# Earlier weight norms, splits and looks in a linear-attention block with a gated FFN

### Which function is being tuned?

```python
xn = layernorm(x)                                  # x: 4 x 1024 x 512, f32
q, k, v, u = split(xn @ W_qkvu.T, 4)               # 16 heads of 32
q, k = silu(q), silu(k)
for block of 64 tokens:                            # kv: 32 x 32 per head
    o = (q * q_decay) @ kv + ((q @ k.T) * diag_decay) @ v
    kv = block_decay * kv + (k * k_decay).T @ v
o = u * o * rsqrt(mean(o * o) + 1e-6)
x = x + o @ W_out.T
xn = layernorm(x)
h = silu(xn @ gate_w.T * gate_s) * (xn @ up_w.T * up_s)   # 1408 wide
out = x + h @ down_w.T * down_s
```

### Which lines change?

Squares of `u` and `o` stand earlier in ACT's list, and with them the norms on PE and the scale chains on DVE. The high and low parts of `o` are made among the keys, those of gate0 and up0 straight after the queries. Four of the looks (gate0, up0, gate1, up1) are done by ACT as a sum of absolute values, into a scratch tile. In the FFN the squares of down0 and down2 go from steps 4 and 7 to 0 and 3, the highs of gate2 and up2 from 0 and 2 to 2 and 3, the low part and look of down0 from 17 to 15.

```diff
--- before.py
+++ after.py
@@ -120,8 +120,8 @@
 FFN_NORMS = {0: "gu2", 11: "down"}
-FFN_SQUARES = {4: ("down0",), 7: ("down2",), 8: ("down1",)}
-FFN_HIGHS = {0: ("gate2",), 2: ("up2",), 13: ("down0",), 15: ("down1",), 17: ("down2",)}
+FFN_SQUARES = {0: ("down0",), 3: ("down2",), 8: ("down1",)}
+FFN_HIGHS = {2: ("gate2",), 3: ("up2",), 13: ("down0",), 15: ("down1",), 17: ("down2",)}
 DOWN_POWERS_AT = 11
@@ -132,7 +132,10 @@
-FFN_LOOKS = {1: ("up1",), 7: ("gate2",), 9: ("up2",), 17: ("down0",)}
+FFN_LOWS = {1: ("up1",), 7: ("gate2",), 9: ("up2",), 15: ("down0",)}
+
+ACT_LOOKS = ("gate0", "up0", "gate1", "up1")
+ACT_LOOKS_AT = {0: "gate1", 3: "up1"}
@@ -261,7 +264,8 @@
         decay_ready, q_table_ready, q_decay_ready = sem("decay_ready"), sem("q_table_ready"), sem("q_decay_ready")
         squares = sem("squares")
         w_hi, w_lo, k0_low = sem("w_hi"), sem("w_lo"), sem("k0_low")
-        looked = sem("looked")
+        looked, act_looked = sem("looked"), sem("act_looked")
+        junk = ctx.enter_context(nc.sbuf_tensor("junk", [P, PIECE // 2], BF16))
         chain, pool_chain = sem("chain"), sem("pool_chain")
         xn_ready, xn2_ready, x_hi, x2_hi, g_hi = sem("xn_ready"), sem("xn2_ready"), sem("x_hi"), sem("x2_hi"), sem("g_hi")
         kd_done, kd_hi, kd_lo, v_hi = sem("kd_done"), sem("kd_hi"), sem("kd_lo"), sem("v_hi")
@@ -565,7 +569,11 @@
             def look(i):
                 pieces = LOOKS[i][0]
-                te.wait_ge(looked, sum(len(ps) for ps, _ in LOOKS[:i + 1]))
+                seen = [p for ps, _ in LOOKS[:i + 1] for p in ps]
+                if pieces[0] in ACT_LOOKS:
+                    te.wait_ge(act_looked, sum(p in ACT_LOOKS for p in seen))
+                else:
+                    te.wait_ge(looked, sum(p not in ACT_LOOKS for p in seen))
                 ps = claim("fl")
                 for n in range(len(pieces)):
                     last = nc.tensor.matmul(ps[:, 0:1], ones[:], low_max[:, i, n:n + 1], start=(n == 0), stop=(n == len(pieces) - 1))
@@ -607,20 +615,20 @@
             normed_transposes("xo", xb, 1, xn_ready, 6)
             token_major("vp", xtp, 2, "v")
             norms("q")
+            norms("u")
             normed_transposes("xo", xb, 2, xn_ready, 7)
             normed_transposes("xo", xb, 3, xn_ready, 8)
             prefix_state(0)
             token_major("vp", xtp, 3, "v")
-            norms("u")
             prefix_state(1)
             prefix_state(2)
             te.wait_ge(freed["xo"], NT)
             feature_major("ko", "k", xto, 0)
             prefix_state(3)
+            norms("o")
             feature_major("ko", "k", xto, 1)
             feature_major("ko", "k", xto, 2)
             feature_major("ko", "k", xto, 3)
-            norms("o")
             last_use = [last_of.get((turn[0] + n) % len(ring)) for n in range(len(ring))]
             order = [ring[(turn[0] + n) % len(ring)] for n in range(len(ring))]
@@ -633,8 +641,8 @@
             feature_major("qo", "q", xto, 0)
             feature_major("qo", "q", xto, 1)
             feature_major("qo", "q", xto, 2)
+            norms("gu0")
             feature_major("qo", "q", xto, 3)
-            norms("gu0")
             token_major("vo", xto, 0, "v")
             k_transposes(0)
             token_major("vo", xto, 1, "v")
@@ -761,6 +769,15 @@
                 else:
                     last = copy(flat[p][0], raw_of(n), scale=w_scale[:, g, scale_no(p):scale_no(p) + 1])
                 last.then_inc(w_hi, 1)
+
+            def look(p):
+
+                i = next(i for i, (ps, _) in enumerate(LOOKS) if p in ps)
+                n = LOOKS[i][0].index(p)
+                act.wait_ge(*low_done(p))
+                if ACT_LOOKS.index(p):
+                    act.wait_ge(act_looked, ACT_LOOKS.index(p))
+                nc.scalar.activation(junk[:], flat[p][1].bitcast(I32), ACT.Abs, accum_out=low_max[:, i, n:n + 1]).then_inc(act_looked, 1)
             def x_high(kind, dst, t, done, scale, ps):
                 act.wait_ge(pe[kind], t + 1)
@@ -856,11 +873,11 @@
             kd_high(1)
             square("q")
             silu_kp(3)
+            square("u")
             x_high("xo", xto, 0, x_hi, X_UP, bank_of["xo", 0])
             x_high("xo", xto, 1, x_hi, X_UP, bank_of["xo", 1])
             v_high("vp", v_pre, 0, 0)
             v_high("vp", v_pre, 1, 1)
-            square("u")
             v_high("vp", v_pre, 2, 2)
             kd_high(2)
             x_high("xo", xto, 2, x_hi, X_UP, bank_of["xo", 2])
@@ -869,15 +886,14 @@
             high("q")
             v_high("vp", v_pre, 3, 3)
             high("u")
-
+            square("o")
             act.wait_ge(pe["xp"], NT)
             act.wait_ge(pe["stp"], 1)
             for g in range(HG):
                 silu_own("ko", k_t, k_parts[0], g, SC_K, IK, k_hi)
                 if g == 0:
-                    square("o")
+                    high("o")
                 if g == 2:
-
                     act.wait_ge(mask_done, 1)
                     square("gu0", ["gate0"])
             act.wait_ge(pe["xo"], NT)
@@ -885,11 +901,11 @@
             act.wait_ge(q_decay_ready, 1)
             for g in range(HG):
                 silu_own("qo", q_t, q_parts[0], g, SC_Q, IQ, q_hi)
-                if g == 1:
-
+                if g == 0:
                     act.wait_ge(pe["ko"], HG)
                     square("gu0", ["up0"])
-            high("o")
+            high("gate0")
+            high("up0")
             act.wait_ge(pe["vp"], NT)
             v_high("vo", v_own, 0, NT)
@@ -897,10 +913,8 @@
             act.wait_ge(k_stacked, STACK_DMAS)
             kd_high(NT)
             v_high("vo", v_own, 1, NT + 1)
-            high("gate0")
             kd_high(NT + 1)
             v_high("vo", v_own, 2, NT + 2)
-            high("up0")
             u_out(0)
             kd_high(NT + 2)
             p_high(0, 0)
@@ -910,9 +924,12 @@
             act.wait_ge(q_stacked, STACK_DMAS)
             act.wait_ge(pe["qo"], HG)
             square("gu1", ["gate1"])
+            look("gate0")
             for c in range(NT):
                 if c + 2 < NT:
                     u_out(c + 1)
+                if c == 1:
+                    look("up0")
                 if c >= 2:
                     act.wait_ge(pe["st"], NT - 1)
@@ -957,6 +974,8 @@
                     act.wait_ge(freed["gu"], k - 1)
                 nc.scalar.activation(silu_g[:, k % 2, :], bank_of["gu", k][:, 0:HALF], ACT.Silu,
                                      scale=sc_gate[:, c:c + 1]).then_inc(silu_done, 1)
+                if k in ACT_LOOKS_AT:
+                    look(ACT_LOOKS_AT[k])
                 if k == GT_SPLIT_AT:
                     x_high("gt", gt, 3, g_hi, 1.0, bank_of["gt", 3])
                 if k >= 1:
@@ -1218,11 +1237,11 @@
             v_low("vp", v_pre, 1, 1)
             in_turn(powers("q"))
             known(ts(SC_Q, pw_of("q"), XW_DOWN, None, ALU.mult))
+            in_turn(powers("u"))
             v_low("vp", v_pre, 2, 2)
             x_low("xo", xto, 2, x_hi, 6, X_UP, bank_of["xo", 2])
             x_low("xo", xto, 3, x_hi, 7, X_UP, bank_of["xo", 3])
             low("q")
-            in_turn(powers("u"))
             v_low("vp", v_pre, 3, 3)
             link(ts(IQ, w_scale[:, GROUP_NO["q"], 0:1], QKV_UP / W_UP, None, ALU.mult))
             link(ts(F_Q, IQ, O_UP / QKV_UP ** 3, None, ALU.mult))
@@ -1242,27 +1261,28 @@
             dve.wait_ge(pe["stp"], 1)
             tt(state0[:], score[0].rearrange("p (g e) -> p g e", g=HG), block_mask.unsqueeze(1).to_broadcast([P, HG, P]),
                ALU.mult).then_inc(state_ready, 1)
+            in_turn(powers("o"))
+            link(tt(norm[:, 2, 0:1], pw_of("u"), pw_of("o"), ALU.mult))
+            known(ts(SC_O, norm[:, 2, 0:1], 1.0 / (G_UP * W_UP), None, ALU.mult))
             for g in range(HG):
                 kq_low(k_t, k_parts, g, IK, k_hi, k_lo)
-                if g == 2:
-                    in_turn(powers("o"))
-                    link(tt(norm[:, 2, 0:1], pw_of("u"), pw_of("o"), ALU.mult))
-                    known(ts(SC_O, norm[:, 2, 0:1], 1.0 / (G_UP * W_UP), None, ALU.mult))
+                if g == 1:
+                    low("o")
             for g in range(HG):
                 kq_low(q_t, q_parts, g, IQ, q_hi, q_lo)
-            in_turn(gate_up_scales(0))
+                if g == 2:
+                    in_turn(gate_up_scales(0))
+            low("gate0")
             v_low("vo", v_own, 0, NT)
             kd_own_made(0)
-            low("o")
+            low("up0")
             v_low("vo", v_own, 1, NT + 1)
             kd_own_made(1)
-            low("gate0")
             v_low("vo", v_own, 2, NT + 2)
             kd_own_made(2)
             weigh(0, 0)
             weigh(0, 1)
             p_low(0, 0)
-            look("gate0")
             for c in range(1, NT):
                 if c == 1:
                     v_low("vo", v_own, 3, NT + 3)
@@ -1277,8 +1297,6 @@
                 p_low(c, 0)
```

(8 more changed lines are left out.)

### Where does the old version spend its time?

The page is one execution under the profiler, slowest core; times in us unless marked ns, Lnnn a source line. Parts: engine busy times, 40 slices in busy tenths (PEclk is TensorE's granted clock), DMA queues, the critical chain, the costliest instruction groups (busy, mean ns, idle before and its releaser), DMA issues.

```text
span 203.4 us, 3718 instructions; the slowest of 8 cores (200.0 to 203.4 us)
## 1 busy us (share of the span) xinstructions
PE 177.2 (87%) x1352; PEld 118.3 (58%) x1352; DVE 158.5 (78%) x364; ACT 129.7 (64%) x253; POOL 53.4 (26%) x65
## 2 busy tenths in 40 slices
PE   7956998997999999998689989668999869869992
PEld 7932544663444546785575548526889748626551
DVE  2679689969952699999999989999596836996055
ACT  3979594976997939878569564642995498500000
POOL 1033040899005427736688500000000000000000
PEclk9999999999999999999969999996999979999998
DMA  4899405004247587920801095306000000000004
GB/s 111 274 306 345 177 35 206 3 0 148 77 190 185 125 206 157 334 81 3 286 30 52 0 213 185 123 3 208 3 0 3 3 3 0 3 3 3 0 35 175
DMA packets 8582, 21.83 MB, mean 107 GB/s; under 512 B 1008, under 2 KB 4336, under 8 KB 7408
## 3 DMA queue, kind: packets, MB, share of 16 engines
q1 hardware_dynamic: 8416, 21.50, 34.4%
q10 hardware_dynamic: 144, 0.02, 0.1%
HBM read 17.32 MB, written 1.05 MB: 90 GB/s over the span
## 4 chain that ended last, share of the span: by engine, by line
DVE 41%; PE 24%; ACT 15%; issue 10%; POOL 5%; DMA 4%; SPq 0%; POOLq 0%; DVEq 0%; ACTq 0%
PE main L467 6%; DVE kvq_up L1070 6%; PE main L560 4%; PE main L712 4%; DMA raw<-w_k 4%; PE sc_ps L712 3%; DVE kd_region L1311 3%; PE sc_ps L560 3%; ACT kvq_up L746 2%; DVE low_max L1093 2%; DVE att_h L1303 2%; DVE att_h L1136 2%; ACT stacks L746 2%; POOL rms L1442 2%; DVE att_h L1131 2%
## 5 line engine op out<-in xcount | busy, mean ns | idle before, releaser
L467 PE MATMUL main<-xto_region,kvq_up 128*128 128x512 f16 x84 | 18.4, 379 | 0.0
L560 PE MATMUL main<-pre_v,gate_region 128*128 128x256 f16 x88 | 14.8, 295 | 3.6 <-issue 2.9
L729 ACT ACTIVATE att_h<-kd_region 128x256 f16<-128x256 f32 x22 | 9.0, 411 | 10.1 <-DVE kd_region L1311 9.7
L560 PE MATMUL main<-pre_v,kvq_up 128*128 128x256 f16 x88 | 14.8, 296 | 0.0
L1361 POOL TENSOR_TENSOR tmp<-kd_region,tmp 128x512 f16<-128x512 f32 x7 | 10.8, 1544 | 13.9 <-DVE xb L1023 8.1
L467 PEld LDWEIGHTS main<-xto_region,kvq_up 128*128 128x128 f16 x84 | 8.2, 99 | 9.4
L560 PE MATMUL sc_ps<-pre_v,gate_region 128*128 128x256 f16 x88 | 13.4, 276 | 0.0
L1070 DVE SCALAR_TENSOR_TENSOR kvq_up<-raw,w_scale,kvq_up 128x2048 f16<-128x2048 f32 (+2 forms) x7 | 11.6, 1682 | 2.2 <-ACT kvq_up L729 2.2
L560 PE MATMUL sc_ps<-pre_v,kvq_up 128*128 128x256 f16 x88 | 13.2, 273 | 0.0
L560 PEld LDWEIGHTS main<-pre_v,gate_region 128*128 128x128 f16 x88 | 8.7, 105 | 6.8 <-issue 3.8
L712 PE MATMUL main<-stacks,att_h 128*128 128x512 f16 x44 | 10.0, 379 | 2.9 <-DVE att_h L1303 2.9
(11 more groups left out here) (225 smaller groups left out, 453.6 us busy)
## 6 DMA issues: line engine op xcount, KB each, us to landing
raw<-w_gate SPq DMA_DIRECT2D x2, 1024.0 KB, 6.6
raw<-w_up SPq DMA_DIRECT2D x2, 1024.0 KB, 7.1
stacks<-tmp SPq DMA_DIRECT2D x12, 128.0 KB, 2.3
stacks<-gate_region SPq DMA_DIRECT2D x12, 128.0 KB, 2.3
xa<-x_pre SPq DMA_DIRECT2D x2, 512.0 KB, 7.0
raw<-w_v SPq DMA_DIRECT2D x2, 512.0 KB, 10.3
xb<-x_own SPq DMA_DIRECT2D x1, 1024.0 KB, 13.2
raw<-w_q SPq DMA_DIRECT2D x1, 1024.0 KB, 16.3
```

The source lines that it names most:

```text
L467: last = nc.tensor.matmul(ps[:], weight(m, s, c)[:, g * P:(g + 1) * P], a[w][:, c, :], start=(c == 0 and n == 0), stop=(c == DC - 1 and n ...
L560: last = nc.tensor.matmul(ps[:, i * HALF:(i + 1) * HALF], weight(m, w, c)[:, cc * P:(cc + 1) * P], x2t[part][:, cc, tok], start=(part == 0 ...
L729: copy = lambda dst, src, **k: nc.scalar.activation(dst, src, ACT.Copy, **k)
```

### How fast was the old version?

| | us |
|---|---|
| median of 3 runs | 206.65 (206.56 to 207.11) |
| profiled execution, its own time | 205.17 |
| span of its slowest core (core 3) | 203.4 |
| PE busy | 177.2 (87%) |
| DVE busy | 158.5 (78%) |
| ACT busy | 129.7 (64%) |
| GpSimd (POOL) busy | 53.4 (26%) |

### What did the forecast say?

PE was taken to bound the kernel from the own keys to the third chunk, so gains come only where PE waits: 0.7 (chunks and keys) + 1.2 + 1.6 + 1.0 (FFN) = 4.5 us, hence 202.2 us, range 199.2 to 205.8.

### Did it help?

Slower: a run takes 0.89% more time than it did.

The changed kernel took 209.14 us (median of 17 runs, 207.68 to 211.09), the kernel before 206.97 us in the same comparison (17 runs, 205.58 to 208.96). The ratio is 1.0089, with a 95% interval of 1.0054 to 1.0124: slower.

The account below looks back on a forecast made before the run.

Parts of the forecast that it names:

- the stall: Behind the first own key, ACT stands some 5 us for o's scale from DVE, then spends 2 us on the high part.
- The charge of 2.8 us for the late keys and queries: Own keys and queries: ACT's wait makes them late, PE's banks absorb part, and 2.8 us is charged as loss.
- The late query stack: Query stack and scores come late with the queries; in the slower case it delays loads so the chunks give nothing back.
- The chunks: Before the third chunk: most of PE's waits, 3.45 us, close; less the 2.8 us charge, about 0.7 us gained.
- The first of the three waits: Chunks: PE's 0.93 us wait, put down to DVE making up0's low part and look, about 3.5 us.
- 3.8 us forecast: FFN: the gain from its three terms, 1.2, 1.6 and 1.0 us.
- The first term: FFN: PE waits 1.53 us for DVE, whose list loses a 1.2 us look just before; 1.2 us back.
- The last, the low part and look of down0 two steps sooner: Before the down product: DVE gets time to catch up; 1.0 us of the 2.95 us wait saved.
- The middle term: Before the last FFN steps: squares of down0 and down2 fill ACT's early idle time; 1.6 of 2.52 us saved.
- the other side: Scale wait reaches PE whole, 5 us; chunks give nothing, FFN gives 3.8; about 208 us; chance of slower 0.16.

Follow-up runs that it names:

- The FFN half alone: Kernel before with only the change's FFN moves of squares, highs and down0's low part and look, and gate1 and up1 looks on ACT: 203.59 us, ratio 0.9857.

### Why the prediction failed: the stall was seen, but not what it does to TensorE

The prediction was 202.2 us with a range of 199.2 to 205.8; the kernel took 209.14 us and was 0.9% slower than before.

**The main cause.** ScalarE makes the high part of o right behind the first own key, but VectorE makes o's scale only behind the low part of u and the state product. ScalarE stood 6.60 us, every key and query behind it came late, and TensorE stood 4.26 us for the squares of up0 and then ran the next query at half clock, 5.28 us instead of 2.75. With VectorE's scale chain for o alone put ahead of the low part of u, and no work added or removed, the waits were 2.50 and 0.57 us, the query took 2.75 us, and the kernel went from a ratio of 1.0089 to 0.9899 of the time before; the scores began 2.9 us later than before instead of 7.0. The moves of o alone, on the kernel before, made it 1.8% slower (1.018), but by another wait, 2.48 us of TensorE for the squares of o, which the changed kernel does not have.

**The charge of 2.8 us for the late keys and queries was the step that failed.** The prediction named the stall and put it at 5 us, plus 2 us for the high part; the stall measured 6.60. It then let TensorE's PSUM banks absorb part of it. That left out that TensorE's own list holds the norms of gate0 and up0 ahead of the fourth query: a matmul that needs the squares of up0, which stand behind the late high part on ScalarE. TensorE did not go past that matmul to the fourth query, though a bank was free for it: with these norms put back behind the query, TensorE ran the query without a wait and stood 1.64 us at the norms instead of 4.26. (That kernel was no faster, 1.0221 of the time before: its scales of gate0 and up0 then came too late for the values.) In the changed kernel the scores began 7.0 us late, not 2.8. The late query stack, which the prediction named too, was not what held them: TensorE did not wait at the scores.

**The clock was left out.** Of the 7 us, 5.28 - 2.75 = 2.5 us are the lower clock, granted at 0.50 from 70.0 to 75.7 us, right behind the 4.26 us in which TensorE did nothing; the wait and the lower clock together are 6.8 us. The Trainium skill, "TensorE: Matmul & The Clock Gate", Part 1, has in its table the states 1.2 GHz (idle) and 2.4 GHz (busy), and says that "activity releases the throttle"; by that rule a long wait is paid again behind it, and the trace agrees: 5.28 us is 1.9 times 2.75.

**The chunks: right in kind, too large.** TensorE's three waits, 3.45 us, were to close with the low part and look of up0 gone from VectorE's list; they fell to 1.52 (0.28, none, 1.24). The last stayed, most likely because the look was not gone but moved: ahead of it ScalarE stood 2.45 us for VectorE in the kernel before, and makes the look itself, 1.05 us, in the changed one. A kernel without that look on ScalarE was not tried. Some further small waits closed as well: from the first scores to the first FFN step TensorE made up 2.9 us. The first of the three waits was misread: it ended at 92.87 us, and VectorE began the low part of up0 only at 92.76. With the scale of o sooner it was 0.99 us again, the three together 2.23, and 2.2 us were made up.

**The FFN: 3.8 us forecast, about 3.0 measured.** The FFN half alone made 0.0143 x 206.97 = 3.0 us (1.7 to 4.3 by its interval). The first term was sound: with the look at gate1 off VectorE, TensorE's wait fell from 1.53 to 0.27 us (1.2 forecast), and with smaller waits the stretch up to the step behind the output product lost 1.9 us. The last, the low part and look of down0 two steps sooner, gave 0.65 of the 1.0 us. The middle term gave nothing: the wait before the last steps was to lose 1.6 us and stood at 2.65 after 2.52. It is not a wait for VectorE's list, which ends there with a flag that TensorE reads: in the kernel before VectorE wrote the flag at 162.9 and the matmul came at 164.55, in the changed one at 165.7 and 168.26. Counted from the first matmul of the step behind the output product (137.88 and 141.66), the flag came 1.0 us sooner and the matmul at the same 26.6 to 26.7 us. With the moves of o alone, whose FFN is that of the kernel before, this stretch took 25.4 us, and with the FFN half alone 25.1 us; in both the granted clock was 1.00 there, 0.94 in the other two. So about 1.3 us of this stretch change with the clock and not with the squares.

**What was named as the other side came close in time, not in mechanism.** It was that the stall reaches TensorE whole, 5 us, and the time is about 208 us, with a chance of 0.16 for slower. It also had the late query stack take the chunks' gain away, which stood at 2.9 us, and no fall of the clock, which took 2.5 us; that its time is near is partly luck. In the two traces the sum is -7.0 + 2.9 + 2.6 = -1.5 us where 4.5 us of gain were forecast: 4.2 us of the difference are the keys and queries, 0.55 the chunks, 1.2 the FFN. The trace before showed the stall, and the diff the matmul behind it; following the squares of up0 through ScalarE's list to TensorE's, and the clock behind the wait, would have left 0.3 us of the gain.

**What the moves ahead of the scores are worth without the stall.** With the scale sooner the whole change stands at 0.9899 (0.9842 to 0.9955), with the FFN half alone at 0.9857 (0.9793 to 0.992). The intervals overlap, so no gain of the first half is shown; in the trace with the scale sooner the scores came 2.9 us later than before and 2.2 us were made up behind them. What TensorE still waits for there, 1.24 and 1.93 us at the values, comes from the scales and highs of gate0 and up0 ahead of the first value; taking these away was not tried.

### What carries over to other kernels?

Before an operation is moved earlier in an engine's list, look up where its last operand is made in the other engine's list; if it is made later, the move turns free work into a wait that everything behind it pays, and the cheap mend is to move the producer first. Follow that wait up to TensorE's own list, to the first instruction that needs anything behind it, and count the clock's fall behind a long TensorE wait as part of the price. When a change has two halves that act in different stages, sum and time them apart: here one gave 1.4% and the other took more than that away.

### What did the hardware show that was not expected?

Code loading may be what ends the wait before the last FFN steps. There TensorE reads VectorE's flag and branches between a shorter and a longer variant of its code. Its wait was 2.38 to 2.69 us in six kernels: in the kernel before it ended 1.5 us after VectorE had written the flag, in the changed kernel 2.4 us after. The DMA view of the changed kernel from 164 to 169 us, 40 slices of 0.125 us, shows two transfers, both instructions:

```profile
DMA  0000050000000000000000000000004000000000
...
q8 instruction: 2, 0.03, 2.5%
```

The second lies in the slice at 167.75 us, half a microsecond before the matmul at 168.26. In the kernel before and in the one with the FFN half alone, one instruction transfer of 0.02 MB likewise lies less than half a microsecond before this matmul. At the down product the transfers lie less clearly: 0.3 us ahead of it in the changed kernel, behind its start in the kernel before. That they cause the waits was not tested. The Trainium skill, "Advanced Engine Details and Errata", Sequencer and Instruction Queues, gives an instruction cache with lines of 16 KB; the size of the transfers, 0.02 MB as the view rounds it, agrees. It gives about 108 ns for a compare-and-branch, and no run here shows a branch alone.

The clock fell behind most of these waits too, and not behind all of them. In the 3.5 us that follow them the mean granted clock was 0.53 to 0.67 in five of the six kernels and 1.00 in the one with the moves of o alone, behind a wait of 2.69 us. Among the values it stayed at 1.00 behind waits of 1.24 and 1.93 us.
